# V projected in transposed form, three quarters of it inside attention; unread products in the score buffers; ternary rounding on ScalarE

### What is the reference?

```python
# 4*512 query rows, 4*1024 keys, 512 channels, 16 heads of 32
q = (layernorm(x) @ Wq + bq).reshape(1, 2048, 16, 32) / sqrt(32)
kv = (ctx_2048 @ Wkv + bkv).reshape(1, 4096, 2, 16, 32)
k, v = kv[:, :, 0], kv[:, :, 1]                    # heads brought forward
q, k = fq_sym(q, axis=-1), fq_sym(k, axis=-1)      # 127 steps, scale per row and head
v = fq_sym(v, axis=2)                              # scale per head channel, max over all 4096 keys
attn = fq_unsigned(softmax(q @ k.T), axis=-1)      # 255 steps of the row's largest
x = x + tanh(g_xattn) * ((attn @ v) @ Wp + bp)
# feed-forward, for w1 and w2:
s = 1 / clip(mean(abs(w)), 1e-5)
wq = clip(round(w * s), -1, 1) / s
```

### What was edited?

The keys and values stage keeps turned context in blocks of 512 rows and stores them in DRAM (`ctx_T`). V is now formed with its channels on the partitions. In this stage only the 128 channels of the first four heads are formed, one of four float32 products of 512 columns in each step; VectorE no longer touches V apart from one largest value for each block. The other three groups of 128 channels are formed in attention: 96 chunks of `ctx_T` are loaded, and a float32 product takes the place of the first three unread ones in the units that have a chunk (`chunk_of`). VectorE takes each group's largest over 4096 values, ScalarE rounds it in four pieces, and a DMA transposes each head.

The ternary rounding moves from VectorE (three passes) to ScalarE (two: add the rounding constant, then the sign). The pieces are stored untransposed in DRAM and are transposed by DMA in attention, where `w1T` and `w2T` first serve as room for V and the chunks. The unread products go to the last 512 columns of the score buffer that holds a 1024-wide part; attention has one output buffer for two before, and ScalarE copies an output one unit earlier (`O_LAG` 4 for 5). GpSimd no longer scales V. The V half of Wkv is loaded behind the first tiles into the buffer of Wp.

```diff
+def values_area(kept):
+
+    return kept["w1T"][:, :, :].rearrange("p k n -> p (k n)").bitcast(F32)
...
+def value_ints_area(kept):
+
+    return kept["w2T"][:, 0:IT // 2, :].rearrange("p k c -> p (k c)")
...
+def ctx_chunk_area(kept, slot):
+
+    first = IT // 2 + 2 * slot
+    return kept["w2T"][:, first:first + 2, :].rearrange("p k c -> p (k c)").bitcast(F32)
...
+        TERN_BUFS = 4
+        tern = [c.sb(f"tern{i}", [P, C], BF16) for i in range(TERN_BUFS)]
...
-        ps_k = c.ps("ps_k", [P, C], F32)
-        ps_v = c.ps("ps_v", [P, C], F32)
+        ps_k = [c.ps(f"ps_k{i}", [P, C], F32) for i in range(2)]
+        ps_v = c.ps("ps_v", [P, BLOCK], F32)
         ps_t = [c.ps(f"ps_t{i}", [P, BLOCKS, P], BF16) for i in range(2)]
-        ps_w = [c.ps(f"ps_w{i}", [P, CT, P], BF16) for i in range(2)]
...
+                    m = g - 2
+                    if live(m, KT):
+                        sp.wait_ge(tern_ready, m + 1)
+                        sp.dma_start(t["terns"][m, :, :], tern[m % TERN_BUFS][:, :]).then_inc(tern_stored[m % TERN_BUFS], 16)
+
+                    j = (g - 5) // PER_BLOCK
+                    if g % PER_BLOCK == 1 and live(j, KEY_BLOCKS):
+                        sp.wait_ge(ctx_kept, PER_BLOCK * (j + 1))
+                        sp.dma_start(t["ctx_T"][j, :, :, :], inT[j % 2][:, :, :]).then_inc(ctx_stored[j % 2], 16)
...
+                    if live(g - 1, KT):
+                        n = g - 1
+                        turned = inT[n // PER_BLOCK % 2]
+                        at = n % PER_BLOCK * P
+                        pe.wait_ge(ctx_kept, n + 1)
+                        after(pe, kv_math, NPER * (n - 2) + 1 if live(n - 2, KT) else 0)
                         for k in range(CT):
-                            last = pe.transpose(ps_w[s % 2][:, k, :], tern[s % 2][:, k * P:(k + 1) * P], kept["identb"][:, :])
-                        last.then_inc(w_turned, 1)
-
-                    if live(g - 1, KT):
-                        r = (s - 1) % 2
-                        after(pe, ctx_kept, g)
-                        after(pe, v_biased, g - 1)
-                        for k in range(CT):
-                            last = pe.matmul(ps_v[:, :], inT[r][:, k, :], wkv[:, k, C:2 * C], start=(k == 0), stop=(k == CT - 1))
-                        last.then_inc(v_ready, 1)
-                        after(pe, kv_math, NPER * (g - 2) + 3 if live(g - 2, KT) else 0)
-                        for k in range(CT):
-                            last = pe.matmul(ps_k[:, :], inT[r][:, k, :], wkv[:, k, 0:C], start=(k == 0), stop=(k == CT - 1))
+                            last = pe.matmul(ps_k[n % 2][:, :], turned[:, k, at:at + P], wk[:, k, :], start=(k == 0), stop=(k == CT - 1))
                         last.then_inc(k_ready, 1)
...
+                    j, k = (g - 4) // PER_BLOCK, (g - 4) % PER_BLOCK
+                    if live(j, KEY_BLOCKS):
+                        if k == 0:
+                            pe.wait_ge(ctx_kept, PER_BLOCK * (j + 1))
+                            after(pe, v_kept, j)
+                        last = pe.matmul(ps_v[:, :], wv[:, k, 0:P], inT[j % 2][:, k, :], start=(k == 0), stop=(k == CT - 1))
+                        if k == CT - 1:
+                            last.then_inc(v_ready, 1)
...
+                def round_weights(m):
+                    n = m % IN_BUFS
+                    act.wait_ge(w_loaded[n], 16 * (m // IN_BUFS + 1))
+                    act.activation(w_in[n][:, :], w_in[n][:, :], ACT.Identity,
+                                   bias=up_down[:, 0:1], scale=kept["w_scale"][:, m % 2:m % 2 + 1]).then_inc(w_upped, 1)
+                    act.wait_ge(w_upped, m + 1)
+                    after(act, tern_stored[m % TERN_BUFS], 16 * (m // TERN_BUFS))
+                    act.activation(tern[m % TERN_BUFS][:, :], w_in[n][:, :], ACT.Sign, bias=up_down[:, 1:2]).then_inc(tern_ready, 1)
+
+                def keep_values(j):
+                    act.wait_ge(v_ready, j + 1)
+                    act.activation(values[:, j * BLOCK:(j + 1) * BLOCK], ps_v[:, :], ACT.Identity,
+                                   bias=kept["bv"][:, 0:1], scale=1.0).then_inc(v_kept, 1)
...
+                        n = g // PER_BLOCK
                         after(act, ctx_turned, g + 1)
-                        after(act, k_ready, g - 1)
-                        act.copy(inT[s % 2][:, :, :], ps_in[s % 2][:, :, :]).then_inc(ctx_kept, 1)
+                        if g % PER_BLOCK == 0 and n >= 2:
+                            act.wait_ge(ctx_stored[n % 2], 16 * (n // 2))
+                            act.wait_ge(v_ready, n - 1)
+                        at = g % PER_BLOCK * P
+                        act.copy(inT[n % 2][:, :, at:at + P], ps_in[g % 2][:, :, :]).then_inc(ctx_kept, 1)
+
+                    if live(g - 1, KT):
+                        round_weights(g - 1)
...
-                        r = (s - 2) % UNROLL
-                        after(act, w_turned, g - 1)
-                        if r % 2:
-                            act.copy(kept["w2T"][:, r // 2 * CT:(r // 2 + 1) * CT, ds((g - 2 - r) * (P // UNROLL), P)],
-                                     ps_w[s % 2][:, :, :]).then_inc(w_kept, 1)
-                        else:
-                            act.copy(kept["w1T"][:, :, ds((g - 2) * (P // 2), P)], ps_w[s % 2][:, :, :]).then_inc(w_kept, 1)
...
-                dve.memset(v_low[:, :], 0.0)
-                dve.memset(v_max[:, :], 0.0).then_inc(v_math, 1)
-                dve.wait_ge(v_math, 1)
-                dve.wait_ge(weights_in, 32)
-
...
+                def largest_values(j):
+                    dve.wait_ge(v_kept, j + 1)
+                    dve.tensor_reduce(v_mag[:, j:j + 1], values[:, j * BLOCK:(j + 1) * BLOCK], AX_X, ALU.max,
+                                      apply_absolute_value=True).then_inc(v_math, 1)
+
...
-                        r = (s - 1) % 2
-                        scale = kept["w_scale"][:, r:r + 1]
-                        n = (g - 1) % IN_BUFS
-                        dve.wait_ge(w_loaded[n], 16 * ((g - 1) // IN_BUFS + 1))
-                        dve.tensor_scalar(w_in[n][:, :], w_in[n][:, :], scale, ROUND, ALU.mult, ALU.add).then_inc(w_math, 1)
+                        r = (g - 1) % 2
...
-                        i, j = (g - 1) // GRP, (g - 1) % GRP
-                        v_tile = v_stage[i % 2][:, :, j, :]
-                        after(dve, v_ready, g)
+                        after(dve, k_ready, g)
                         after(dve, kv_math, done)
-                        if j == 0:
-                            after(dve, v_stored[i % 2], 16 * V_STORES * (i // 2))
-                        dve.tensor_tensor(v_tile, heads(ps_v[:, :]), heads(bkv[:, C:2 * C]), ALU.add).then_inc(v_biased, 1)
-                        dve.wait_ge(w_math, 2 * g - 1)
-                        dve.tensor_scalar(w_in[n][:, :], w_in[n][:, :], -ROUND, -1.0, ALU.add, ALU.max).then_inc(w_math, 1)
-                        dve.wait_ge(v_biased, g)
-                        dve.tensor_tensor(heads(v_max[:, :]), v_tile, heads(v_max[:, :]), ALU.max).then_inc(kv_math, 1)
-                        dve.scalar_tensor_tensor(heads(v_low[:, :]), v_tile, -1.0, heads(v_low[:, :]), ALU.mult, ALU.max).then_inc(kv_math, 1)
-                        dve.wait_ge(w_math, 2 * g)
-                        after(dve, w_turned, g - 2)
-                        dve.tensor_scalar(tern[r][:, :], w_in[n][:, :], 1.0, None, ALU.min).then_inc(tern_ready, 1)
-                        if isinstance(g, int) and g == KT:
-
-                            dve.wait_ge(kv_math, done + 2)
-                            dve.tensor_tensor(v_max[:, :], v_max[:, :], v_low[:, :], ALU.max).then_inc(v_mag, 1)
-                        after(dve, k_ready, g)
-                        dve.tensor_tensor(raw[r][:, :], ps_k[:, :], bkv[:, 0:C], ALU.add).then_inc(kv_math, 1)
-                        dve.wait_ge(kv_math, done + 3)
+                        dve.tensor_tensor(raw[r][:, :], ps_k[r][:, :], bk[:, :], ALU.add).then_inc(kv_math, 1)
+                        dve.wait_ge(kv_math, done + 1)
...
-                dve.wait_ge(mag_turned, 1)
-                dve.tensor_reduce(v_col[:, 0, :], ps_v[:, :].rearrange("p (k q) -> p k q", q=P), AX_X, ALU.max).then_inc(v_math, 1)
-                dve.wait_ge(v_math, 2)
-                dve.tensor_scalar(v_col[:, 1, :], v_col[:, 0, :], 1.0 / 127.0, 1e-8, ALU.mult, ALU.max).then_inc(v_math, 1)
-                dve.wait_ge(v_math, 3)
-                dve.reciprocal(v_col[:, 2, :], v_col[:, 1, :]).then_inc(v_math, 1)
-                dve.wait_ge(scales_turned, 1)
-                dve.tensor_copy(kept["v_inv"][:, :], ps_v[:, :])
-                dve.tensor_copy(kept["sv"][:, :], v_col[:, 1, :])
...
+                    j = (g - 9) // PER_BLOCK
+                    if g % PER_BLOCK == 1 and live(j, KEY_BLOCKS):
+                        largest_values(j)
...
+                dve.wait_ge(v_math, KEY_BLOCKS)
```

(199 more changed lines are left out.)

142 lines of the change are left out of this document (82 added, 60 removed).

### Where does the old version spend its time?

How to read it: one execution, slowest core, us unless ns; L and a number is a source line. 1 busy time by engine, 2 the same in 40 slices (tenths; PEclk the granted TensorE clock), 3 DMA queues, 4 the chain that set the end, 5 groups by cost and what they waited for, 6 DMA issues and landing times. The chain is left out here.

```text
span 1895.7 us, 36102 instructions
## 1 busy us (share of the span) xinstructions
PE 1651.9 (87%) x14072; PEld 819.5 (43%) x14072; DVE 1750.5 (92%) x2416; ACT 1367.8 (72%) x1315; POOL 1340.7 (71%) x1309
## 2 busy tenths in 40 slices
PE   8799999688888888888888888888888887679994
PEld 4445555334444444444444444444444443223331
DVE  7799999799999999999999999999999995478995
ACT  4434444378888888888888888888888884577872
POOL 0132222269999999999999999999999997435440
PEclk9899999879999999999999999999999998889997
DMA  6624454346756657766568666667665685013213
GB/s 222 231 80 137 142 155 140 125 98 139 146 119 144 144 119 145 132 139 141 131 136 145 118 145 149 122 144 127 138 145 124 139 150 136 17 39 83 73 39 78
DMA packets 641837, 240.75 MB, mean 127 GB/s; under 512 B 574265, under 2 KB 609145, under 8 KB 641410
## 3 DMA queue, kind: packets, MB, share of 16 engines
q1 hardware_dynamic: 640290, 235.51, 54.6%
q0 software_dynamic: 704, 1.62, 0.2%
q10 hardware_dynamic: 672, 1.31, 0.2%
HBM read 67.68 MB, written 27.30 MB: 50 GB/s over the span
## 5 line engine op out<-in xcount | busy, mean ns | idle before, releaser
L820 DVE TENSOR_SCALAR_CACHE_REDUCE att_scaled<-att_scores,layer_nsq 128x1536 f32<-128x1536 f32 (+1 forms) x768 | 1199.1, 1639 | 11.0 <-PE att_scores L792 10.6
L884 ACT ACTIVATE att_pairs<-att_scaled,att_bias_row 128x4096 uint8<-128x4096 f32 x256 | 950.3, 3712 | 183.3 <-POOL att_bias_row L832 157.8
L840 POOL CAST att_probsT<-att_pairsT 128x2048 bf16<-128x2048 uint8 x512 | 953.6, 1891 | 23.4 <-DMA att_pairsT<-att_pairs 9.3
L792 PE MATMUL att_scores<-first_k_head,first_q_head 96*128 96x512 bf16 x1024 | 295.1, 392 | 77.5 <-DVE att_scaled L820 66.2
L792 PE MATMUL att_scores<-att_k_head,att_q_head 96*128 96x512 bf16 x1024 | 286.2, 382 | 67.4 <-DVE att_scaled L820 63.4
L803 PEld LDWEIGHTS att_ps_o<-att_v_head,att_probsT 128*128 128x128 bf16 x8192 | 242.7, 96 | 63.3 <-POOL att_probsT L840 3.1
L803 PE MATMUL att_ps_o<-att_v_head,att_probsT 128*128 128x32 bf16 x8192 | 244.8, 176 | 2.1 <-POOL att_probsT L840 2.1
L779 PE MATMUL att_ps_o<-first_k_head,first_q_head 96*128 96x512 bf16 x768 | 207.9, 381 | 2.6 <-ACT layer_o_sum L876 2.6
L779 PE MATMUL att_ps_o<-att_k_head,att_q_head 96*128 96x512 bf16 x768 | 207.5, 379 | 0.0
L792 PEld LDWEIGHTS att_scores<-first_k_head,first_q_head 96*128 96x128 bf16 x1024 | 80.1, 98 | 223.4 <-DVE att_scaled L820 157.5
L792 PEld LDWEIGHTS att_scores<-att_k_head,att_q_head 96*128 96x128 bf16 x1024 | 79.0, 97 | 203.3 <-DVE att_scaled L820 146.4
(11 more groups left out here) (170 smaller groups left out, 1817.8 us busy)
## 6 DMA issues: line engine op xcount, KB each, us to landing
k_parts<-kv_k_stage SPq DMA_DIRECT2D x16, 768.0 KB, 4.7
q_w_in<-in_L_ffn_w_dram SPq DMA_DIRECT2D x32, 256.0 KB, 2.8
kv_weights_ctx_in<-in_ctx_dram SPq DMA_DIRECT2D x32, 256.0 KB, 4.6
kv_weights_w_in<-in_L_ffn_w_dram SPq DMA_DIRECT2D x32, 256.0 KB, 3.1
v_raws<-kv_v_stage SPq DMA_DIRECT2D x16, 512.0 KB, 4.4
att_v_raw<-v_raws SPq DMA_DIRECT2D x32, 256.0 KB, 2.9
att_k_head<-k_parts SPq DMA_DIRECT2D x96, 64.0 KB, 2.4
first_k_head<-k_parts SPq DMA_DIRECT2D x84, 64.0 KB, 2.4
```

The costliest lines, as they stand in the source:

```text
L792: last = pe.matmul(buffer[:, x:x + 512], q_head[slot][:, at:at + P], k_head[slot][:, STARTS[j] + x:STARTS[j] + x + 512], start=True, stop= ...
L820: dve.tensor_scalar(scaled[u][:, STARTS[j]:STARTS[j] + WIDTHS[j]], scores[(g * NCH + j) % 2][:, 0:WIDTHS[j]], kept["nsq"][:, g:g + 1], Non ...
L840: pool.tensor_copy(probsT[g % C_BUFS][:, parity * HALF:(parity + 1) * HALF, :].rearrange("p k q -> p (k q)"), turned.rearrange("p (n two) ...
L884: act.activation(pairs[g % R_BUFS][:, :].bitcast(U8).rearrange("p (c two) -> p two c", two=2), scaled[u][:, :].rearrange("p (two c) -> p t ...
```

### How long did it take before?

| | |
|---|---|
| median of 3 runs | 1903.54 us (1901.65 to 1904.4) |
| the profiled execution | 1897.55 us, span 1895.7 us |
| TensorE busy | 1651.9 us (87%) |
| VectorE busy | 1750.5 us (92%) |
| ScalarE busy | 1367.8 us (72%) |
| GpSimd busy | 1340.7 us (71%) |
| keys and values stage | about 88 to 376 us of the span |
| attention | about 376 to 1595 us |

### What happened to the run time?

Change in run time: -2.5%.

The changed kernel took 1855.42 us (median of 4 runs, 1849.33 to 1858.0) against 1903.1 us for the kernel before on the same chip: a ratio of 0.975, interval 0.9735 to 0.9765. On another chip it took 1863.43 us against 1901.88 us, a ratio of 0.9791, interval 0.977 to 0.9811. So it is faster by 2.1 to 2.5%. Its two medians differ by 8.0 us, those of the kernel before by 1.2 us.

The account below looks back on a forecast made before the run. TensorE, with VectorE close behind, was taken to bound the projection and VectorE attention. From 1903.5 us, 74 less for the projection, 15 more for maxima and 8 for stalls gave 1853 us, range 1835 to 1885.

Parts of the forecast that it names:

- ScalarE becomes the limit, at 6.0 to 6.2 us a tile, and the stage loses 74 us: Keys and values projection: ScalarE's row of 5.87 us plus hand-offs sets the tile instead of 8.41 us; 74 us less.
- TensorE keeps about 5.4 us: Projection tile: TensorE loses 2.74 us of V products and about 0.3 us of ternary transposes; about 5.4 us stay.
- VectorE loses some 5 us of work and is no limit: Projection tile: VectorE loses six passes, some 5 us, and does not set the tile.
- Three maxima at about 5 us each, 15 us more: Attention: three VectorE maxima over 4096 values, about 5 us each with two small steps, all on the path; 15 us more.
- 8 us for stalls around the rounding and the longer DMA transposes: Attention: rounding in four pieces mostly fits ScalarE's slack; 8 us added for stalls around it and longer DMA transposes.
- The strongest way to the other side: Attention: chunk loads and extra transposes delay probability transposes, VectorE waits 0.35 us in 256 units, 90 us; about 1920 us; slower: 0.08.

### Why was the prediction right, and which of its steps were not?

The forecast was 1853 us, in a range of 1835 to 1885, and the time was 1855.42 us. Two errors of about 9 us in opposite directions are hidden in that agreement: in the two profiled executions the projection gave 82.9 us and not 74, and attention cost 31.7 us and not 23. That they cancel is luck.

**The main cause.** The time fell because one projection tile takes 5.90 us instead of 8.40 us; the whole stage took 206.0 us instead of 288.9 us. Before, TensorE was busy all of the time and VectorE 97.5% of it, so both had to lose work. With the products for three quarters of V put back on TensorE (unread) the tile took 7.98 us and the kernel 1929.57 us. With three passes like those for V put back on VectorE the tile took 7.21 us and the kernel 1904.59 us: the projection was still 38.8 us shorter than before the change, and attention took 39.8 us back. With the ternary rounding back on VectorE they were 6.37 us and 1874.77 us.

**ScalarE becomes the limit, at 6.0 to 6.2 us a tile, and the stage loses 74 us.** Right in mechanism. ScalarE is idle only while it waits in its row for GpSimd, and with one of its rounding passes left out the tile fell from 5.90 to 5.41 us. The row without hand-offs was put at 5.87 us, and the tile was 5.90: the 0.1 to 0.3 us added for hand-offs were not there. That is 80 us in 32 tiles, and the ends of the stage gave 3 more, so the term was 82.9 us and not 74. Inside the row luck helped: the two rounding passes took 0.82 + 0.72 us and not 2 x 0.62, yet ScalarE was busy for 4.59 us a tile (77.84% of 5.90) where the sum had 4.60.

**TensorE keeps about 5.4 us.** Right: 5.41 us where it was the limit, with a rounding pass of ScalarE left out. Its busy share in the changed kernel (96%) would have said 5.68 us.

**VectorE loses some 5 us of work and is no limit.** The conclusion held, the margin was wrong. Its 8.2 us of before less 5 would leave about 3 us, and it was busy for 88.43 of 100 us, that is 5.2 us a tile. The step that failed was to take a pass's time as fixed. The passes for K that VectorE keeps took 3.6 us a tile before, by the sum of their means, and 5.0 us after, with no change to their code. A product with both inputs in SBUF took 0.69 us where GpSimd was idle and 1.25 to 1.53 us (means) where it ran beside a GpSimd pass, as the shorter tile made it do. The Trainium skill ("SBUF — State Buffer", Who interferes with whom) says that a VectorE instruction with two SBUF inputs contends with a GpSimd instruction that reads SBUF, while a reduction never does. The traces agree: with a rounding pass of ScalarE left out, the reduction ran beside a GpSimd pass and stayed at 0.69 us, and so did the pass that reads its matrix from PSUM, while a product with both inputs in SBUF took 1.63 us. A rounding pass with one input in SBUF was slowed too: its mean rose from 0.43 to 0.69 us.

**Three maxima at about 5 us each, 15 us more.** The size was close: 4.41 us for the reduction and 0.3 us for two small steps. Missed was what follows. TensorE idles for 4.78 us meanwhile, and its clock falls. The timeline and a window of the changed kernel:

```profile
520.65 4.41 DVE L896 TENSOR_REDUCE att_v_largest<-layer_w1T 128x1 f32<-128x4096 f32 x1
...
525.39 1.82 DVE L911 TENSOR_SCALAR_CACHE_REDUCE att_scaled<-att_scores,layer_nsq 128x1536 f32<-128x1536 f32 x1
...
531.00 1.82 DVE L911 TENSOR_SCALAR_CACHE_REDUCE att_scaled<-att_scores,layer_nsq 128x1536 f32<-128x1536 f32 x1 [0.84 <-PE att_scores L868]
```

```profile
527.27 1.03 PE L868 MATMUL att_scores<-first_k_head,first_q_head 96*128 96x512 bf16 x2 [4.78 <-DVE att_scaled L911]
528.10 1.49 PE L846 MATMUL att_scores<-first_k_head,first_q_head 96*128 96x512 bf16 x3
...
531.69 0.81 PE L868 MATMUL att_scores<-first_k_head,first_q_head 96*128 96x512 bf16 x3
```

```profile
527.20:531.60 4.40, 4.33 (x11) 1.54 (x12) 3.56 (x7) 1.61 (x2) 1.19 (x3) 0.52 0.62 119
```

The granted clock is 0.52 there, the lower of its two levels (1.2 of 2.4 GHz), and three products that take 0.81 us otherwise take 1.49. The next unit is 0.93 us longer, with a wait of 0.84 us of VectorE for its scores. The Trainium skill ("TensorE: Matmul & The Clock Gate", What's actually happening) says that the gate follows how busy the engine has been recently; the trace agrees, with 0.52 behind the 4.78 us in which TensorE was idle. Each maximum costs 4.74 us in its own unit (4.41 us and the two small steps with their gaps) and 0.93 us in the next, 5.67 us, three of them 17.0 us.

**8 us for stalls around the rounding and the longer DMA transposes.** Too small, and at the wrong place. The rounding in pieces did fit in ScalarE's slack: unit 54 alone, after the last piece, is 0.23 us long. The stalls stand at head boundaries, where TensorE waits for the next head's K: four waits of 10.4 us in all, 4.6 the longest, in a wait list from 330 to 1530 us.

```profile
PE att_scores L868 <- DMA first_k_head<-k_parts: 10.4, 4, 4.6
```

SyncE's row of work at the third head, and TensorE's wait there:

```profile
440.74 2.90 SPq L814 DMA_TRANSPOSE att_pairsT<-att_pairs  x1
443.68 0.58 SPq L779 DMA_DIRECT2D first_k_head<-k_parts  x1
444.94 2.44 SPq L814 DMA_TRANSPOSE att_pairsT<-att_pairs  x1
447.43 0.85 SPq L789 DMA_DIRECT2D layer_w2T<-ctx_T  x1
448.33 0.90 SPq L779 DMA_DIRECT2D first_k_head<-k_parts  x2
```

```profile
452.69 1.46 PE L868 MATMUL att_scores<-first_k_head,first_q_head 96*128 96x512 bf16 x3 [4.57 <-DMA first_k_head<-k_parts]
```

TensorE is idle from 448.12 us, and SyncE issues the head's last two K loads at 448.33 us: most of the wait is that they are issued late. Before them SyncE spends 2.90 and 2.44 us to issue two probability transposes, whose median was 1.6 us before, and 0.85 us to issue a chunk load. The loads then land late too: K loads there take 3.5 us (median) against 2.4 before, and the probability transposes 4.6 against 3.8, with the DMA engines 0.94 busy from 350 to 450 us. A load landing 1.1 us sooner would by this leave some 3.5 of the 4.57 us (an estimate). With 92 of the 96 chunk loads left out the DMA share fell to 0.75, the stalls at the third, seventh and eleventh head went, and the kernel took 1844.75 us against 1863.43 us beside it. So the chunk loads are the cause of these three; how much of it is their bytes and how much their place in SyncE's row, no run separates.

In the first execution attention's 31.7 us are: 17.0 for the maxima, 9.5 for waits at four head boundaries, 3.8 more between the last VectorE unit and the last stage, and 1.4 elsewhere. The tail was not isolated. This execution was a short one: in five others of the same attention code attention took 1256.2 to 1266.4 us and not 1248.7, 7.5 to 17.7 us more. The kernel before has one profiled execution to compare with, and that was 6 us under its median, so 31.7 us is the difference of two short executions. The 8 us between the two medians of the same kernel on two chips have not been traced to one cause. In the two profiled executions the difference is attention's (1248.7 and 1259.7 us), and most of it stands at the head boundaries.

**The strongest way to the other side**, DMA traffic that makes VectorE wait in each unit, 90 us in all: the traffic does cost time, but not in that way. A unit took 4.68 us in the median before and after; VectorE waits at a few heads and not in each unit, and leaving nearly all chunk loads out gave back 18.7 us. The time of about 1920 us that was given for it does not follow from its terms either: 1903.5 - 74 + 15 + 90 is 1934.5 us.

### What carries over to other kernels?

When two engines both stand within 3% of a stage's limit, taking work off one is worth little by itself (with VectorE relieved and TensorE's V products back, a tile took 7.98 us of 8.40): add up, for every engine, its work after the change with the in-order waits it keeps, and the longest row is the new tile. A stage that bulk loads are moved into pays where a load with a deadline shares the queue; to issue the next head's data before the bulk traffic or further ahead is the next thing to try, which no run here did. A long pass on the engine that TensorE waits for costs its own length and then, here, 4.4 us of TensorE at the lower clock (0.93 us of time).

### What did the runs show of the hardware that was not expected?

- A VectorE product with both inputs in SBUF took 0.69 us alone and up to 1.63 us beside GpSimd. With three passes added two of these took 1.53 and 1.37 us, and the product by the scale fell back to 0.69 us: the cost goes to whichever pass meets GpSimd, and which side pays differs: with a rounding pass of ScalarE left out, a product that began 0.04 us ahead of a GpSimd pass kept its 0.69 us, and the GpSimd pass took 1.67 us and not 1.16. A pass with one input in SBUF pays too: with the ternary rounding back on VectorE its last pass took 1.37 us, against 0.41 us before.
- TensorE read as 96% busy did its tile in 5.41 us when ScalarE was shortened, 5% below what that share implied.
- A ScalarE pass over 128x512 float32 took 0.82 us with a scale and a bias per partition, 0.72 us with a bias alone, 0.62 us as a cast and 0.58 us as a copy from PSUM.
- SyncE spent up to 3.5 us to issue one probability transpose from 350 to 500 us, with a median of 2.6 us at a DMA share of 0.94 in the first 100 us of it. The median was 1.9 us with nearly all chunk loads left out (0.75), and 1.6 us in the kernel before.
